# A DLRM tower in which every table is gathered from memory, with one buffer of rows, instead of some tables being looked up on TensorE

### What does this kernel compute?

```python
e = jnp.stack([tbl_0[ids[:, 0]], tbl_1[ids[:, 1]], ..., tbl_31[ids[:, 31]]], axis=1)   # 2048 x 32 x 256
iu, ju = jnp.triu_indices(32, k=1)
z = jnp.einsum('bnd,bmd->bnm', e, e)[:, iu, ju]                                        # 2048 x 496
h = jnp.concatenate([z, dense_ctx], axis=1)                                            # 2048 x 512
h = jnp.maximum(h @ W_top1 + b_top1, 0.0)                                              # 512 x 512
h = jnp.maximum(h @ W_top2 + b_top2, 0.0)                                              # 512 x 256
y = h @ W_top3                                                                         # 256 x 1
```

### What does the change do?

The hot tables go, and with them their loads, their split into bf16 parts, the one-hot matrices and the look-ups on PE. All 32 fields of all 16 tiles are gathered: 4 samples x 32 fields are the 128 rows of one gather, 32 gathers to a tile. There is one buffer `rows` instead of two; a gather of a group of four slots waits until PE has turned that group of the tile before. POOL's program is unrolled over the tiles, and reads its row numbers straight from `rows_all`. The last dots of a tile are done after the first turn of the next. The dense values are loaded once. W_top1 and W_top2 are issued at the start instead of after some of the gathers of the first tile, and ACT waits for them before its first copy. Samples and hidden units are laid out in another order, which changes no arithmetic. The core of the diff:

```diff
-    with eng.Fori(1, STEPS - 1) as i:
-        body(i, False, False)
-    body(STEPS - 1, False, True)
+    body(1, False, True)
+    with eng.Fori(2, TILES) as i:
+        body(i, False, False)
+ORDER = (("t", 0), ("p", 3), ("t", 1), ("t", 2), ("d", 0), ("t", 3), ("t", 4), ("d", 1), ("t", 5), ("t", 6), ("d", 2), ("t", 7))
+AFTER = {"feature": 3, "layer1": 5, "layer2": 6, "layer3": 7}
...
-        rows = [sb(f"rows{u}", [P, N - min(HOTS_FIRST[u], HOTS[u], HOTS_LAST[u]), D]) for u in range(2)]
+        rows = sb("rows", [P, G, D])
...
-                    pool.wait_ge(rows_now_set, known[u])
-                    if not first:
-                        pool.wait_ge(ring_ready, turned_count[u])
-                    for kind, w in schedule(first and u == 0, last and u == 1):
-                        if kind == "turn":
-                            for k in gathers(w, hots(first, last, u)):
-                                pool.indirect_dma_start(
-                                    rows[u][:, k, :], None, table,
-                                    bass.IndirectOffsetOnAxis(ap=rows_now[:, u, k:k + 1], axis=0),
-                                ).then_inc(rows_landed[u][w], 16)
+            for t in range(TILES):
+                if t < 2:
+                    pool.wait_ge(rows_known, t + 1)
+                for w in range(NG):
+                    if t:
+                        pool.wait_ge(ring_ready, 2 * (use_of_turn(t - 1, t == 1, w) + 1))
+                    for k in range(w * FG, (w + 1) * FG):
+                        pool.indirect_dma_start(
+                            rows[:, k, :], None, table,
+                            bass.IndirectOffsetOnAxis(ap=rows_all[:, t, k:k + 1], axis=0),
+                        ).then_inc(rows_landed[w], 16)
...
-                for h in range(hot):
-                    for v in range(VC):
-                        for part in range(PARTS):
-                            pe.matmul(bank[:, h, :], hot_part[:, part, h, v, c * P:(c + 1) * P],
-                                      one_hot[:, u, v, h, :], start=(v == 0 and part == 0),
-                                      stop=(v == VC - 1 and part == PARTS - 1))
...
+            copy(turned[:, c, w * FG * Q:(w + 1) * FG * Q, :].rearrange("p s f -> p (s f)"),
+                 ring_ps[slot][:, c, :, :].rearrange("p f s -> p (f s)")).then_inc(ring_moved[c], 1)
...
+            act.wait_ge(weights_landed, 48)
+            act.wait_ge(ends_turned, 1)
+            act.copy(ends_sb[:], hid2_ps[:, 0, 0:2 * C2]).then_inc(ends_moved, 1)
```

More of the change, by code:

```diff
@@ L37 @@
 F32 = mybir.dt.float32
-BF16 = mybir.dt.bfloat16
 I32 = mybir.dt.int32
@@ L45, with sample_order @@
 FG = 4
[L46 to L50, removed]
 RING = 3
+HIDDEN = 512
 def slot_order(table_rows):
-    by_size = sorted(range(len(table_rows)), key=lambda f: (table_rows[f], -f))
-    hot = sorted(by_size[:HOT])
-    return hot + [f for f in range(len(table_rows)) if f not in hot]
+    return list(range(len(table_rows)))
+def sample_order(n_samples):
+    return np.arange(n_samples).reshape(-1, SQ, P // SQ).transpose(0, 2, 1).reshape(-1)
 def pick_order(fields, n_dense):
@@ L73, in pick_order @@
             order.append(row(j, j + k) if j + k < n else row(j + k - n, j + 1))
[L74 to L98, removed]
+    order += [n * (n - 1) // 2 + d for d in range(n_dense)]
+    rows = np.array(order).reshape(-1, P).T
+    columns = np.arange(HIDDEN).reshape(P, -1).T.reshape(-1)
+    return rows[:, :, None], columns[None, None, :]
+ORDER = (("t", 0), ("p", 3), ("t", 1), ("t", 2), ("d", 0), ("t", 3), ("t", 4), ("d", 1), ("t", 5), ("t", 6), ("d", 2), ("t", 7))
+AFTER = {"feature": 3, "layer1": 5, "layer2": 6, "layer3": 7}
 def lay_out_ids(ids, fields):
     n_samples, n = ids.shape
[L105 to L112, removed]
+    tiles = ids[sample_order(n_samples).reshape(P, -1).T][:, :, fields]
+    out = tiles.reshape(-1, P // SQ, SQ, n).transpose(1, 3, 0, 2).reshape(P, -1, SQ)
+    return np.ascontiguousarray(out, dtype=np.int32)
 def first_rows(n_tiles, table_rows, fields):
-    n = len(fields)
     begin = np.concatenate([[0], np.cumsum(table_rows)])
[L120 to L124, removed]
+    return np.tile(begin[fields], P // len(fields)).astype(np.float32).reshape(P, 1)
 def dlrm_tower(nc, dense, ids, starts, table, table_rows, fields, w1, b1, w2, b2, w3, out):
-    TILES, N = starts.shape[1:]
+    TILES, G = ids.shape[1:]
     B = TILES * P
@@ L144, in dlrm_tower @@
     USES = NG + BLOCKS
[L145 to L150, removed]
+    assert G == N and H1 == HIDDEN and DC == 2 and ND == HALF and USES == len(ORDER) and USES % RING == 0
     with ExitStack() as ctx:
@@ L231, in dlrm_tower, with uses_of, use_of_turn, pick @@
         y_stored = sem("y_stored")
-        def pick(copy, u, half):
+        def uses_of(i, first):
+            if first:
+                for n, (kind, k) in enumerate(x for x in ORDER if x[0] != "p"):
+                    yield n, n % RING, kind, k
+            else:
+                for n, (kind, k) in enumerate(ORDER):
+                    yield i * USES + (n - 1), (n - 1) % RING, kind, k
+        def use_of_turn(i, first, w):
+            place = ORDER.index(("t", w))
+            return (place - 1 if w else 0) if first else i * USES + (place - 1)
+        def pick(copy, half):
             j, end = ((0, HALF - 1), (HALF - 1, N - 1))[half]
@@ L237, in pick @@
             pairs = bass.AP(flat.tensor, flat.offset + (N + 1) * j + 1, [list(flat.ap[0]), [N + 1, end - j], [1, HALF]])
-            return copy(picked[:, u, j * HALF:end * HALF].rearrange("p (j k) -> p j k", k=HALF), pairs)
-        block = ctx.enter_context(nc.Block())
[L242 to L262, removed]
-            with eng.Fori(1, STEPS - 1) as i:
-                body(i, False, False)
-            body(STEPS - 1, False, True)
[L267 to L271, removed]
@@ L272, in dlrm_tower, with tiles @@
-        IDS_USE = 8
-        first_row = [sum(table_rows[:f]) for f in fields[:HOT]]
+            return copy(picked[:, j * HALF:end * HALF].rearrange("p (j k) -> p j k", k=HALF), pairs)
+        def tiles(eng, body):
+            body(0, True, False)
+            body(1, False, True)
+            with eng.Fori(2, TILES) as i:
+                body(i, False, False)
+        block = ctx.enter_context(nc.Block())
         @block.sync
         def _(sp):
[L278 to L287, removed]
-            with nc.allow_non_contiguous_dma(reason="a bias column for each partition, a few hundred elements"):
[L289 to L294, removed]
-                    if not first:
-                        sp.wait_ge(feat_ready, i * 2 + (u - 1))
-                    sp.dma_start(picked[:, u, F1 - ND:], dense[bass.ds(i * (2 * P) + u * P, P), :]).then_inc(dense_landed[u], 16)
-            steps(sp, body)
@@ L340, in _ @@
         @block.tensor
         def _(pe):
-            def ring_free(i, u, first, use):
-                if not (first and u == 0 and use < RING):
-                    for moved in ring_moved:
-                        pe.wait_ge(moved, i * (2 * USES) + (u * USES + use + 1 - RING))
-            def look_up(u, hot, bank, c):
-                for h in range(hot):
-                    for v in range(VC):
-                        for part in range(PARTS):
-                            pe.matmul(bank[:, h, :], hot_part[:, part, h, v, c * P:(c + 1) * P],
-                                      one_hot[:, u, v, h, :], start=(v == 0 and part == 0),
-                                      stop=(v == VC - 1 and part == PARTS - 1))
@@ L357, in turn @@
-            def turn(i, u, first, last, use, w):
-                ring_free(i, u, first, use)
-                bank = [ring_ps[use % RING][:, c, :, :] for c in range(DC)]
-                hot = hots(first, last, u)
-                if w == 0 and hot:
-                    if first:
-                        pe.wait_ge(parts_made_act, 2 * HOT)
-                        pe.wait_ge(parts_made_dve, 2 * HOT)
-                    pe.wait_ge(one_hot_made, i * 2 + u)
-                    for c in range(DC):
-                        look_up(u, hot, bank[c], c)
-                n = len(gathers(w, hot))
-                if first:
-                    before = 0
-                else:
-                    n_first, n_inner = (len(gathers(w, hot[u])) for hot in (HOTS_FIRST, HOTS))
-                    before = i * (16 * n_inner) + 16 * (n_first - n_inner)
-                pe.wait_ge(rows_landed[u][w], before + 16 * n)
-                for c in range(DC):
-                    for k in gathers(w, hot):
-                        turned_row = pe.transpose(bank[c][:, (k + hot) % FG, :], rows[u][:, k, c * P:(c + 1) * P], ident[:])
-                    turned_row.then_inc(ring_ready, 1)
@@ L383, in dot, with moved_up_to @@
-            def dot(i, u, hot, order, use, b):
-                waited = 0
-                for g in range(BG):
-                    if g % FG == 0:
```

(246 more changed lines are left out.)

183 lines of the change are left out of this document (44 added, 139 removed).

### Where does the old version spend its time?

The page is one execution under the profiler, slowest core; times in us unless marked ns, Lnnn a source line. Parts: engine busy times, 40 slices in busy tenths (PEclk is TensorE's granted clock), DMA queues, the critical chain, the costliest instruction groups (busy, mean ns, idle before and its releaser), DMA issues.

```text
span 1143.8 us, 12921 instructions
## 1 busy us (share of the span) xinstructions
PE 639.5 (56%) x5008; PEld 573.2 (50%) x5008; DVE 252.0 (22%) x681; ACT 184.3 (16%) x598; POOL 467.4 (41%) x497
## 2 busy tenths in 40 slices
PE   2207366293662936539274482835729266393698
PEld 2106166193551926429273382824729156291597
DVE  2006023041130402204031140311404013040232
ACT  1004021030110202002020120201203021020232
POOL 6770714607245071541706327073360723617100
PEclk9658568597685967759576595866958569595698
DMA  5530301303122030220302203031130311303100
GB/s 150 177 103 8 105 28 55 88 1 101 38 63 80 5 106 28 73 69 15 104 18 83 60 28 104 6 95 47 37 101 0 105 37 49 89 14 104 31 1 1
DMA packets 28811, 68.86 MB, mean 60 GB/s; under 512 B 11579, under 2 KB 12347, under 8 KB 28539
## 3 DMA queue, kind: packets, MB, share of 16 engines
q0 software_dynamic: 23520, 64.26, 19.7%
q1 hardware_dynamic: 5270, 4.31, 1.2%
HBM read 68.52 MB, written 0.01 MB: 60 GB/s over the span
## 4 chain that ended last, share of the span: by engine, by line
PE 46%; issue 25%; another core or an unknown queue 22%; DVE 3%; ACT 2%; POOL 1%; DMA 1%; SPq 0%; ACTq 0%; DVEq 0%
PE ring_ps L399 20%; PE ring_ps L380 9%; PE feat_ps L433 9%; PE ring_ps L353 3%; PE hid_ps L447 2%; DVE squares L630 1%; POOL rows L333 1%; PE hid_ps L455 1%; PE feat_ps L423 1%; PE ring_ps L476 1%; ACT blocks L550 0%; ACT feats L650 0%; ACT turned L537 0%; DVE hot_part L586 0%
## 5 line engine op out<-in xcount | busy, mean ns | idle before, releaser
L333 POOL DMA_INDIRECT rows<-in_table,rows_now x490 | 466.7, 952 | 596.3 <-PE ring_ps L399 448.7
L399 PE MATMUL ring_ps<-turned 128*128 128x128 f32 x2048 | 252.4, 283 | 45.0 <-DVE blocks L550 41.1
L380 PE MATMUL ring_ps<-ident,rows 128*128 128x128 f32 x980 | 167.1, 305 | 192.1 <-issue 171.2
L399 PEld LDWEIGHTS ring_ps<-turned 128*128 128x128 f32 x2048 | 244.2, 199 | 53.0 <-DVE blocks L550 42.8
L380 PEld LDWEIGHTS ring_ps<-ident,rows 128*128 128x128 f32 x980 | 128.4, 156 | 223.1 <-issue 214.0
L433 PE MATMUL feat_ps<-feats,w_sb 128*128 128x128 f32 x480 | 100.9, 363 | 172.0 <-issue 120.3
L433 PEld LDWEIGHTS feat_ps<-feats,w_sb 128*128 128x128 f32 x480 | 91.5, 275 | 178.8 <-issue 125.3
L353 PE MATMUL ring_ps<-one_hot,hot_part 125*128 125x128 bf16 x1056 | 78.2, 227 | 50.6 <-issue 50.1
L550 DVE COPY blocks<-ring_ps 32x256 f32<-32x256 f32 x128 | 53.0, 414 | 223.8 <-PE ring_ps L399 162.4
L353 PEld LDWEIGHTS ring_ps<-one_hot,hot_part 125*128 125x128 bf16 x1056 | 64.8, 101 | 61.2 <-issue 61.1
L541 DVE COPY turned<-ring_ps 128x18 f32<-128x18 f32 (+10 forms) x196 | 31.3, 167 | 263.9 <-remote 135.6
(11 more groups left out here) (37 smaller groups left out, 150.1 us busy)
## 6 DMA issues: line engine op xcount, KB each, us to landing
rows<-in_table,rows_now POOLq DMA_INDIRECT x490
hot_rest<-in_table SPq DMA_DIRECT2D x2, 1000.0 KB
w_sb<-in_W_top SPq DMA_DIRECT2D x1, 1024.0 KB
w_sb<-in_W_top SPq DMA_DIRECT2D x1, 512.0 KB
picked<-in_dense_ctx SPq DMA_DIRECT2D x16, 8.0 KB
ids_all<-in_ids SPq DMA_DIRECT2D x1, 238.0 KB, 2.7
starts_sb<-in_starts SPq DMA_DIRECT2D x1, 224.0 KB, 2.8
ids_all<-in_ids SPq DMA_DIRECT2D x1, 34.0 KB, 1.8
```

The lines of the kernel that those rows point to most:

```text
L333: pool.indirect_dma_start(rows[u][:, k, :], None, table, bass.IndirectOffsetOnAxis(ap=rows_now[:, u, k:k + 1], axis=0),).then_inc(rows_lan ...
L380: turned_row = pe.transpose(bank[c][:, (k + hot) % FG, :], rows[u][:, k, c * P:(c + 1) * P], ident[:])
L399: last = pe.matmul(product, x, x, start=(c == 0), stop=(c == DC - 1))
```

### How fast was the old version?

| | before |
|---|---|
| time without profiler, median of 3 | 646.59 us (646.3 to 646.83) |
| span of the profiled execution | 1143.8 us |
| POOL busy in it | 467.4 us, 497 instructions |
| PE busy in it | 639.5 us, 5008 instructions |
| DVE and ACT busy in it | 252.0 and 184.3 us |
| mean granted clock of PE | 0.728 of full speed |
| moved by DMA | 68.86 MB |

### What was expected?

The prediction took POOL's rate of issuing gathers, one every 1.252 us, to bound the kernel. It summed 646.6 us before, 27.5 for 22 more gathers and 1 for group waits to 675 us, range 663 to 690.

### Did it help?

The kernel now needs 3.5% more time.

The changed kernel took 669.0 us (median of 4, 668.42 to 669.32) beside 646.44 us of the kernel before (median of 4, 645.74 to 646.83). The ratio is 1.0346, with a 95% interval of 1.0332 to 1.0360: slower by 22.6 us. The forecast was 675 us, within 663 to 690.

The account below looks back on a forecast made before the run.

Parts of the forecast that it names:

- POOL's rate of issue bounds the kernel before: Gathers on POOL: one starts every 1.252 us, so the last of 490 is issued at 617.9 us at the earliest.
- POOL waited 448.7 us for PE: Profile before: these waits do not fit into 646.59 us and were said to belong to the stretched profiled execution.
- the look-ups are off the path: Look-ups on PE, 78.2 us of records: taking them away was said to be off the path that sets the end.
- The strongest counter-case: Timed gathers beat the profiler's 1.252 us, PE set the pace; dropping look-ups saves 61 us, leaving 586; faster: chance 0.12.
- one buffer, the waits for each group and the late first copies on ACT do no harm: PE has 9 us to spare before POOL returns to a group after 35 us; ACT's delay is within that slack.
- the forecast 1 us for the waits: POOL's wait at each group: a few hundredths of a us each, about 1 us in all.
- 31 having been forecast: PE per tile: 16 ring pieces and the tower, 31 us, against 40.1 us of gather issue.
- The 27.5 us for 22 gathers: POOL: 22 more gathers, 512 in all, on the path that sets the end, add 27.5 us.
- the remainder: Behind the last gather's issue at 617.9 us, the timed 646.59 us leave 28.7 us.
- about what the tail needs: The 28.7 us were put down to landing, last turn and dots, transposing, picking and three layers.
- a step of 1.252 us from 7.03 to 82.79 us: POOL's trace before, unrolled first step of the loop: gathers hold this step, 0.95 us busy and 0.30 before the next.

### Why was the prediction right, and where its sum was off?

**The main cause.** The change makes the kernel slower because it issues 512 gathers instead of 490 and POOL issues one each 1.25 us and never waits for TensorE. With only that done to the kernel before (every table gathered, the rest kept), the time went from 647.37 to 675.27 us. Taking 60 gathers out of the changed kernel gave 594.2 instead of 669.0 us, 1.25 us for each.

**That POOL's rate of issue bounds the kernel before, in spite of a profile in which POOL waited 448.7 us for PE.** Right. The profiled execution lasted 1143.8 us and the timed ones 646.6. The step between gathers was 1.25 us in the stretched profile and in the others alike, and 489 such steps fill all of the timed execution but its start, its tail and the few us told below. In a trace of nearly the same kernel that was not stretched (its 490 gathers kept, most look-up matmuls left out, span 646.2 us) POOL never waited for PE longer than its usual gap of 0.30 us. What stretched that one profile stays open: the kernel before with its look-ups whole and only four subtractions shortened was profiled with a span of 639.7 us.

**That the look-ups are off the path.** Right. With 1012 of the 1056 look-up matmuls left out the kernel before took 647.17 us beside 647.37. The strongest counter-case was that the step of 1.25 us is the profiler's, that PE sets the pace, and that the time falls to 586 us. Its second part fails on this run, and its first on the 60 gathers taken out, which saved 1.25 us each in the time.

**That one buffer, the waits for each group and the late first copies on ACT do no harm.** Right, and the forecast 1 us for the waits was too much: POOL's idle time before a gather behind a fulfilled wait is 0.30 us, as before any other, and from the first to the last gather the step is 1.250 us. PE needs 32 us of records for a tile (319.7 us in the 400 us from 100 to 500 us, ten tiles), 31 having been forecast, against 40.0 us of gathers.

**The sum: 675 us, measured 669.0.** The 27.5 us for 22 gathers are right. The step that failed is the remainder. The prediction took the time of the 490 gathers from the measured time before, was left with 28.7 us, called these "about what the tail needs" without adding up the tail, and carried them over whole to the new kernel. (The last of 490 gathers starts 489 steps behind the first, at 616.6 and not 617.9 us, so the remainder by its own figures is 30.0 us.) In the unstretched trace nearest to the kernel before, the one with most look-ups left out, the tail is 646.2 - 622.4 = 23.8 us. Most of the rest was in front of the last gather, 6.7 us: four gathers that were held back by the 2.29 us subtractions on DVE which split the hot tables. The change removes these subtractions with the tables. With each subtraction cut to 8 elements a partition the kernel before took 5.9 us less (640.66 beside 646.58), and with the hot tables gone besides, 667.58 us. On the spans the account closes: 646.2 + 27.5 for 22 steps - 6.7 for the delays - 0.5 for a first gather at 3.79 instead of 4.33 us + 0.5 for a tail of 24.3 instead of 23.8 us = 667.0 us, beside 666.9 measured. Each span is that of a single execution, and executions of one kernel differ by more than 1 us (the kernel before took 643.97 to 648.6 us on one chip), so the close agreement is in part luck. A gain of 6.7 us, which the prediction had not seen, hid a quarter of the price of the 22 gathers; the stated range of 663 to 690 us was wide enough to take it in.

**A row that was read too lightly.** The prediction said that the profile before holds the gathers at a step of 1.252 us from 7.03 to 82.79 us, through the first two tiles. One of the 60 gathers in this stretch does not keep to it. Timelines of DVE and POOL in the kernel before:

```profile
25.50 2.29 DVE L586 TENSOR_TENSOR hot_rest<-hot_rest,hot_part 125x2048 f32<-125x2048 f32 x1 [3.25 <-issue]
...
25.81 2.81 POOL L333 DMA_INDIRECT rows<-in_table,rows_now  x1 [0.30 <-issue]
28.92 0.95 POOL L333 DMA_INDIRECT rows<-in_table,rows_now  x1 [0.30 <-issue]
```

It takes 2.81 us, under a subtraction from 25.50 to 27.79 us, and the prediction did not ask what made it long. This row alone showed 1.9 us of the 6.7.

### What carries over to other kernels?

When one engine issues at a constant step from start to end, count its instructions: the span is the first start, the steps between first and last instruction (one fewer than the instructions), and the tail, and work saved on an engine that waits for it is worth nothing. Where the span of a profile is far from the timed executions, trust durations and steps in it, not waits. When the remainder of such a sum is put down to "the tail", measure the tail by itself, and look at every instruction in the row that is longer than its median, for a change may remove its cause.

### What did the runs show of the hardware?

A subtraction on DVE with two operands in SBUF (125x2048 f32, 2.29 us) holds back a gather that POOL starts meanwhile. In the two unstretched traces that have whole subtractions eight of eight such gathers took 2.22 to 2.96 us instead of 0.95, and each ended 0.82 us after the subtraction's end; with subtractions of 166 ns no gather was long. The Trainium skill's page "SBUF — State Buffer", section "SBUF: two separate sides", says that a DVE operation with two inputs in SBUF, when it meets a GpSimd operation that reads SBUF, takes a port pair which the two engines share, exclusively and for the whole instruction. A gather reads its row numbers from SBUF in these kernels, and the trace agrees: the gathers wait to the end of the subtraction rather than run more slowly beside it. A gather already under way was not held, and held up nothing: in the trace with most look-ups left out the subtraction at 43.66 us began 0.48 us before the gather of 43.19 us had ended, and it took the usual 2.29 us and that gather the usual 0.95. What counted was that a gather started under a subtraction. Which part of a gather needs the shared ports is not shown.

The operations with one input that the changed kernel does from SBUF to SBUF did nothing of the kind. Of its 32 transposes of 1.02 us each, 30 ran beside POOL's gathers, in 15 pairs of 1.96 us or more, so that a gather started under each pair, and no gather of this trace but the first is longer than 0.95 us.
